# A root apart for tile 0, ScalarE copies for tiles 0 and 1, Wq's magnitude ahead of z of tile 8, in a linear-attention block on eight cores

## The chip, the cores and the metric

The kernel runs on the 8 cores of one Trainium2 chip. Each core runs the same program on its own share of the work and there is no traffic between cores. The time is the device time of the slowest core, in microseconds (us); the median of the runs before is 154.57 us (154.39 to 171.57 over three runs). In the names below PE is TensorE (matmul), DVE is VectorE, ACT is ScalarE, POOL is GpSimd, and SP is SyncE, which issues most DMAs. Each engine runs its own queue of instructions in the order written, and waits on semaphores where it needs another engine's result.

## The reference, cut to what matters

```
xn = layer_norm(x) * norm_g + norm_b                  # x: 2 x 2048 x 512
q, k, v = xn @ Wq + bq, xn @ Wk + bk, xn @ Wv + bv    # 16 heads of 32
q = softmax(q, over a head's 32); k = softmax(k, over the 2048 tokens)
ctx = einsum('bnhd,bnhl->bhdl', k, v);  y = einsum('bnhd,bhdl->bnhl', q, ctx)
scale, shift = split(silu(cond) @ emb_W + emb_b)
h = layer_norm(y) * (1 + scale) + shift               # with its own gain and bias
out = x + cond * (silu(h) @ out_W + out_b)
```

Four cores share a batch. Each computes k and the context over all 2048 tokens of its batch, and q and the output over its own 512.

## The kernel before, in words

Tokens come in 16 tiles of 128, in pairs (one load of 512 KB for a pair), and in four groups of four tiles. Matmuls are made exact enough by splitting an operand into two float16 parts, high and low: weights (`wk`, `wq`, `wo`), the normalised tokens z (`zh`, `zl` in `z16`), the exponentials e, and the silu output. A product is three passes: high x high, high x low, low x high.

**The front.** DVE computes mean and variance of each tile (`stats_x`, `aggregate_x`, L619 and L623, `pair_stats` for two tiles). POOL turns them into 1/sigma and -mean/sigma (`root_x`, L381 to L389; semaphores `x_root`, `x_stat_ready`; the table `ROOTS` counts the calls). ACT makes z in float32 (`make_z`, L446), DVE makes its high half straight from x (`high_z`, L628), POOL subtracts for the low half (`low_z`, L330). Tiles 0 to 3, 6 and 7 are turned by PE (`turn_z`, L998, copied out by ACT, `keep_zT`, L468), the others by a DMA transpose that SP issues (L267). Meanwhile DVE finds the largest magnitude of Wk (`size_part`, L725; `size_weight`), PE spreads it over the partitions with a matmul (`spread_size`, L1080), DVE makes a power of two of it (`scale_weight`), and Wk is split (`high_weight_k` L751, `low_weight` L759).

**K.** `first_group_k` and then `product_k(h, j)` for groups h = 1 to 3 and column blocks j = 0 to 3, 12 matmuls of 512 columns each (L1014). ACT copies a finished block out (`keep_k`, L473) and DVE takes the maximum over its tokens (`column_max`, L642). The loop over (h, j) on DVE also holds, at fixed (h, j), Wq's magnitude, its scale, its low part, the row of biases through Wq (`sum_bias(0)`, L668 to L674) and the front half of the embedding sum (`sum_emb_front`, L681 and L684). PE adds `t_bias` up with a matmul after (3, 1) (`spread_bias(0)`, L1096). With all four groups seen, `finish_max(j)` gives the shift of the exponent.

**q, e and G.** PE makes q of its own four tiles (`product_q`, L986). ACT computes exp of k, 16 pieces n = 4h + j (`exp_k`, L490, and its float16 copy, L495), DVE the low half (`low_e`, L661), SP turns each piece by a DMA transpose (L295). DVE reads q out of PSUM (`keep_q`, L703), takes the maximum of a head (`max_q`, L708), POOL subtracts, ACT exponentiates, DVE sums. PE accumulates G = z^T e group after group (`product_g`, L1065); group h waits for the four transposes of pieces 4h to 4h+3.

**The end.** G times the value weights (L1165), scaled per head, times q gives y (L1188). DVE takes its statistics, POOL the root (`root_y`), ACT and DVE normalise, PE turns (L1194), ACT applies silu (L582), DVE splits (L942, L949), PE multiplies by out_W (L1203, L1210, L1251), DVE adds the residual (L956), SP stores.

## Time and profile before

| what | us |
|---|---|
| median of three runs | 154.57 |
| the profiled execution | 154.08 |
| its span, slowest core (core 4) | 152.3 |
| spans of cores 0 to 7 | 151.7, 150.4, 148.3, 152.0, 152.3, 152.0, 149.4, 151.7 |
| granted clock of cores 0 to 7 | 0.978, 1.000, 1.000, 0.987, 0.978, 0.986, 1.000, 0.989 |
| busy on core 4: PE, DVE, ACT, POOL | 137.4, 116.2, 71.2, 66.8 |

The span is the time from the first to the last instruction of a core; 1.8 us of the execution lie outside it. Busy times tell which engine is most occupied, not which one the end waits for. The clock is the share of full speed that TensorE was granted, as a mean over the span. The views used below are the list of cores, the list of waits of one engine, timelines (start, length, engine, line, operation, output and input, count, and in brackets the idle time before and what ended it), and tables of stretches.

### The profile page before, as it was taken

What the parts mean: (1) busy time and instruction counts of PE and PEld (TensorE: products, weight loads), DVE (VectorE), ACT (ScalarE), POOL (GpSimd) and SP (SyncE); (2) the same over time, 40 slices, a digit from 0 to 9 for tenths busy, and PEclk for the clock granted to TensorE, in tenths of its full rate; (3) what the DMA queues carried; (4) which work ended last, traced back from release to release, by engine and by line L of the source; (5) the groups of instructions that cost most, each with busy time, mean ns of one, the idle gap of its engine ahead of it and who ended that gap; (6) DMA issues with size and microseconds to landing.
All of it is one profiled execution on the core that took longest, in us unless ns stands there. A gap on an engine that the chain in (4) does not pass through costs nothing.

```text
span 152.3 us, 2186 instructions; the slowest of 8 cores (148.3 to 152.3 us)
## 1 busy us (share of the span) xinstructions
PE 137.4 (90%) x761; PEld 79.5 (52%) x761; DVE 116.2 (76%) x233; ACT 71.2 (47%) x123; POOL 66.8 (44%) x87
## 2 busy tenths in 40 slices
PE   0399999899999993899999999999999999978992
PEld 0388889754444441334344444456444567864541
DVE  0589999179899289957798999999994381687692
ACT  3046319794491641049958890109205411158600
POOL 4264795998690000000066993995891000072000
PEclk9999999999999999569999999999999999999999
DMA  3999930956999997432746709640382000000026
GB/s 114 205 330 302 291 145 15 258 149 132 160 278 223 228 327 168 170 127 52 138 78 129 138 0 66 122 92 0 71 167 40 4 0 0 0 0 0 4 79 197
DMA packets 32526, 19.03 MB, mean 125 GB/s; under 512 B 27875, under 2 KB 28163, under 8 KB 32516
## 3 DMA queue, kind: packets, MB, share of 16 engines
q1 hardware_dynamic: 32464, 18.88, 52.5%
q8 instruction: 6, 0.10, 0.3%
q14 instruction: 4, 0.03, 0.1%
q10 hardware_dynamic: 52, 0.02, 0.1%
HBM read 11.03 MB, written 1.05 MB: 79 GB/s over the span
## 4 chain that ended last, share of the span: by engine, by line
PE 56%; DVE 18%; POOL 9%; issue 6%; DMA 5%; ACT 3%; SPq 2%; DVEq 0%; POOLq 0%
PE ps L1065 27%; PE ps L986 7%; DMA x_own<-in_x 5%; PE ps L1014 5%; DVE k_max L642 4%; PE ps L1203 4%; POOL z L330 3%; DVE z L628 3%; PE ps L1188 3%; POOL root L385 3%; DVE bn L619 2%; PE ps L1165 2%; PE ps L1096 2%; DVE wq L759 2%; PE ps L1251 2%
## 5 line engine op out<-in xcount | busy, mean ns | idle before, releaser
L1065 PE MATMUL ps<-zT,z 128*128 128x512 f16 x192 | 42.4, 379 | 0.0
L1014 PE MATMUL ps<-zT,wk 128*128 128x512 f16 (+1 forms) x208 | 41.1, 358 | 0.0
L1014 PEld LDWEIGHTS ps<-zT,wk 128*128 128x128 f16 x208 | 20.8, 101 | 20.0 <-issue 4.0
L1065 PEld LDWEIGHTS ps<-zT,z 128*128 128x128 f16 x192 | 18.7, 98 | 21.5
L330 POOL TENSOR_TENSOR z<-z_sb,z 128x512 f16<-128x512 f32 x16 | 19.0, 1214 | 4.4 <-ACT z_sb L446 4.4
L342 POOL TENSOR_TENSOR x_ring<-x_ring,q_max 128x512 f32<-128x512 f32 x4 | 5.3, 1330 | 33.0 <-DVE q_max L708 33.0
L661 DVE TENSOR_TENSOR raw_c<-z_sb,raw_c 128x512 f16<-128x512 f32 x16 | 15.6, 997 | 1.5 <-ACT raw_c L495 1.3
L473 ACT ACTIVATE kT<-ps,inv_k 128x512 f32<-128x512 f32 x16 | 10.7, 680 | 8.0 <-PE ps L1014 8.0
L642 DVE TENSOR_REDUCE k_max<-kT 128x1 f32<-128x512 f32 x16 | 10.5, 676 | 5.2 <-ACT kT L473 5.1
L490 ACT ACTIVATE z_sb<-kT,m_neg 128x512 f32<-128x512 f32 x16 | 11.4, 710 | 5.9 <-DVE m_neg L655 5.9
L495 ACT ACTIVATE raw_c<-z_sb 128x512 f16<-128x512 f32 x16 | 10.1, 630 | 6.5 <-DMA zT<-raw_c 6.0
L628 DVE TENSOR_SCALAR z<-x_ring,mv,root 128x512 f16<-128x512 f32 x12 | 8.2, 728 | 4.8 <-POOL root L385 4.8
L446 ACT ACTIVATE z_sb<-x_ring,nmr,root 128x512 f32<-128x512 f32 x12 | 9.0, 808 | 4.4 <-POOL nmr L389 4.4
L986 PE MATMUL ps<-wq,zT 128*128 128x512 f16 x48 | 10.7, 379 | 0.0
L468 ACT ACTIVATE zT<-ps 128x1024 f16<-128x1024 f16 x6 | 6.0, 1021 | 8.7 <-PE ps L998 8.7
L425 POOL TENSOR_SCALAR y_half_v<-y_mv 128x1 f32<-128x1 f32 (+1 forms) x3 | 0.7, 235 | 19.2 <-DVE y_mv L925 19.2
L373 POOL TENSOR_SCALAR wv<-wv,cols 128x512 f32<-128x512 f32 x4 | 7.7, 1946 | 2.2 <-DVE t_bias L674 2.2
L1007 PE MATMUL ps<-cols,raw_a 128*128 128x1 f32 x32 | 6.8, 322 | 1.5 <-DVE cols L768 1.5
L986 PEld LDWEIGHTS ps<-wq,zT 128*128 128x128 f16 x48 | 4.6, 98 | 6.0 <-DVE x_ring L703 0.5
L619 DVE BATCH_NORM_STATS2 bn<-x_ring 128x6 f32<-128x512 f32 x12 | 7.6, 678 | 0.0
L1007 PEld LDWEIGHTS ps<-cols,raw_a 128*128 128x128 f32 x32 | 6.7, 296 | 1.7 <-DVE cols L768 1.6
L503 ACT ACTIVATE x_ring<-ps 128x512 f32<-128x512 f32 x4 | 2.3, 596 | 11.1 <-PE ps L1075 11.1
(128 smaller groups left out, 218.2 us busy)
## 6 DMA issues: line engine op xcount, KB each, us to landing
x_ring<-in_x SPq DMA_DIRECT2D x6, 512.0 KB, 10.3
raw_a<-in_Wk SPq DMA_DIRECT2D x4, 256.0 KB, 6.4
raw_b<-in_Wq SPq DMA_DIRECT2D x1, 1024.0 KB, 14.8
raw_c<-in_emb_W SPq DMA_DIRECT2D x1, 1024.0 KB, 6.9
wv<-in_Wv SPq DMA_DIRECT2D x1, 1024.0 KB, 6.6
raw_a<-in_emb_W SPq DMA_DIRECT2D x1, 1024.0 KB, 8.8
raw_b<-in_out_W SPq DMA_DIRECT2D x1, 1024.0 KB, 6.5
out_own<-z_sb SPq DMA_DIRECT2D x3, 256.0 KB, 3.0
```

The lines of the kernel that those rows point to most:

```text
L330: pool.tensor_tensor(zl[:, t, :], z_sb[:, t // 2 % 2, t % 2, :], zh[:, t, :], ALU.subtract).then_inc(S["zl_ready"], 1)
L473: act.activation(kT[:, j, h * W:(h + 1) * W], ps[:, K_BANK + j, :], ACT.Identity, scale=inv_k[:, 0:1]).then_inc(S["k_ready"], 1)
L490: act.activation(ek[:, n % ES, :], kT[:, j, h * W:(h + 1) * W], ACT.Exp, bias=m_neg[:, j:j + 1], accum_out=s_part[:, j, h:h + 1]).then_inc ...
L495: act.activation(eT[:, n % ES, 0, :], ek[:, n % ES, :], ACT.Copy).then_inc(S["eh_ready"], 1)
L619: dve.bn_stats(bn6[:, t % TG, :], x_of(g)[:, u, :]).then_inc(S["x_stats"], 1)
L628: dve.tensor_scalar(zh[:, t, :], x_of(g)[:, t % 2, :], mv[:, t, 0:1], root[:, t:t + 1], ALU.subtract, ALU.mult).then_inc(S["zh_ready"], 1)
L642: dve.tensor_reduce(k_max[:, j, h:h + 1], kT[:, j, h * W:(h + 1) * W], AX.X, ALU.max).then_inc(S["kmax_done"], 1)
L661: dve.tensor_tensor(eT[:, n % ES, 1, :], ek[:, n % ES, :], eT[:, n % ES, 0, :], ALU.subtract).then_inc(S["el_ready"], 1)
L986: last = pe.matmul(ps[:, bank, :], part(j), w[:, s, j, :], start=(n == 0), stop=(n == 3 * C - 1))
L1007: last = pe.matmul(ps[:, BIAS_BANK, j:j + 1], raw_a[:, i, j * P:(j + 1) * P], cols[:, NB + i:NB + i + 1], start=(i == 0 and j == 0), stop= ...
L1014: last = pe.matmul(ps[:, K_BANK + j, first:end], wk[:, s, i, j * P:(j + 1) * P], zT[:, zT_slot(h), sz, i, first:end], start=(begins and i ...
L1065: last = pe.matmul(ps[:, G_BANK + c, :], z[:, t, c * P:(c + 1) * P], e[:, s, t % TG, :], start=(t == 0 and n == 0), stop=(t == 2 * NP - 1 ...
```

## The change

It touches five places. (1) On POOL the root of tile 0 is taken before that of tile 1, and ACT copies z of tiles 0 and 1 to the high half, which DVE computed before. On PE both turns now precede the first `spread_size`, and two of the four columns of k's bias are taken later. (2) On DVE `pair_stats(3)` goes behind the low part of Wk; Wq's magnitude goes ahead of `high_z(4)` and its scale behind it; Wq's low part and `sum_bias(0)` are in the K loop at (1, 1) and (2, 0) instead of (2, 2) and (2, 3); `sum_emb_front` goes behind the fourth `low_e`. (3) On ACT Wq's high part follows `keep_k(1, 0)`. (4) Both halves of emb_W go through one buffer, `raw_a`: the second half is loaded once the first is summed. The third tile of q has a PSUM bank of its own. (5) At the end DVE normalises the first tile of y instead of the second, from mean and root alone, and `turn_q(3)` goes ahead of the products of y.

The diff, cut where a change of a name or of a count repeats:

```diff
+        def q_bank(t):
+            return (T_BANK, T_BANK + 1, BIAS_BANK, T_BANK)[t]
...
                     load_x(7)
-                elif t == 3 * TG - 1:
-                    sp.dma_start(emb_parts[0], chunked(emb_W)[:, 0:C // 2, :]).then_inc(S["emb_front_in"], 16)
-
-            sp.dma_start(wv[:, :, :], chunked(Wv)).then_inc(S["wv_in"], 16)
 
             sp.wait_ge(S["wk_lo"], C)
             sp.wait_ge(S["kb_done"], 1)
-            sp.dma_start(emb_parts[1], chunked(emb_W)[:, C // 2:C, :]).then_inc(S["emb_back_in"], 16)
+            sp.dma_start(emb_part, chunked(emb_W)[:, 0:C // 2, :]).then_inc(S["emb_front_in"], 16)
+            sp.dma_start(wv[:, :, :], chunked(Wv)).then_inc(S["wv_in"], 16)
...
+                if n == C - 1:
+                    sp.wait_ge(S["emb_front_summed"], 1)
+                    sp.dma_start(emb_part, chunked(emb_W)[:, C // 2:C, :]).then_inc(S["emb_back_in"], 16)
...
+            def root_tiles(first, end):
+
+                t = slice(first, end)
+                n = roots_for(first)
+                pool.wait_ge(S["x_aggr"], end)
...
-                pool.tensor_tensor(root[:, t], half_v[:, t], minus_half[:, :].broadcast_to([P, 2 * (end - first)]),
+                pool.tensor_tensor(root[:, t], half_v[:, t], minus_half[:, :].broadcast_to([P, end - first]),
                                    ALU.pow).then_inc(S["x_root"], 1)
                 pool.wait_ge(S["x_root"], n)
                 pool.wait_ge(S["x_step"], 2 * n)
                 pool.tensor_tensor(nmr[:, t], root_t[:, t], root[:, t], ALU.mult).then_inc(S["x_stat_ready"], 1)
...
+            def root_x(first, end):
+                root_tiles(2 * first, 2 * end)
+
+            root_tiles(0, 1)
+            root_tiles(1, 2)
...
-                pool.tensor_scalar(y_root_t[:, t], y_mv[:, t, 0], -1.0, None, ALU.mult).then_inc(S["y_step"], 1)
-                pool.wait_ge(S["y_step"], 2 * n + 1)
+                if n > 0:
+                    pool.tensor_scalar(y_root_t[:, t], y_mv[:, t, 0], -1.0, None, ALU.mult).then_inc(S["y_step"], 1)
+                pool.wait_ge(S["y_step"], 2 * n if n > 0 else 1)
                 pool.tensor_tensor(y_root[:, t], y_half_v[:, t], minus_half[:, :].broadcast_to([P, end - first]),
                                    ALU.pow).then_inc(S["y_root_ready"], 1)
-                pool.wait_ge(S["y_root_ready"], n + 1)
-                pool.wait_ge(S["y_step"], 2 * n + 2)
-                pool.tensor_tensor(y_nmr[:, t], y_root_t[:, t], y_root[:, t], ALU.mult).then_inc(S["ystat_ready"], 1)
+                if n > 0:
+                    pool.wait_ge(S["y_root_ready"], n + 1)
+                    pool.wait_ge(S["y_step"], 2 * n + 1)
+                    pool.tensor_tensor(y_nmr[:, t], y_root_t[:, t], y_root[:, t], ALU.mult).then_inc(S["ystat_ready"], 1)
...
                     act.wait_ge(S["zl_ready"], 2 * NP)
-                    act.wait_ge(S["emb_front_summed"], 1)
...
-            make_z(0)
-            make_z(1)
+            for t in range(2):
+                make_z(t)
+                act.wait_ge(S["z_ready"], t + 1)
+                act.activation(zh[:, t, :], z_sb[:, 0, t, :], ACT.Copy).then_inc(S["zh_ready"], 1)
...
-            for j in range(C):
-                keep_k(1, j)
-                if j in (0, 1):
-                    make_z(12 + 2 * j)
-                    make_z(13 + 2 * j)
-            keep_k(2, 0)
-            keep_k(2, 1)
+            keep_k(1, 0)
             act.wait_ge(S["scale_ready"], 2)
             for i in range(C):
                 high_weight_q(i)
-            keep_k(2, 2)
-            keep_k(2, 3)
+            keep_k(1, 1)
+            make_z(12)
+            make_z(13)
+            keep_k(1, 2)
+            make_z(14)
+            make_z(15)
+            keep_k(1, 3)
+            for j in range(C):
+                keep_k(2, j)
             keep_k(3, 0)
             keep_k(3, 1)
             exp_k(0)
...
-            normalise_y(0)
-            for j in range(C):
-                silu(0, j)
+            silu(0, 0)
+            silu(0, 1)
+            normalise_y(1)
+            silu(0, 2)
+            silu(0, 3)
...
@@ -761,16 +777,14 @@
 
 
             stats_x(0)
+            aggregate_x(0)
             stats_x(1)
-            aggregate_x(0)
             aggregate_x(1)
             dve.wait_ge(S["prm_turned"], 1)
             dve.tensor_copy(cols[:, :], ps[:, SMALL_BANK, PRM_AT:PRM_AT + NR]).then_inc(S["cols_ready"], 1)
             for j in range(C):
                 dve.wait_ge(wk_in[j], 16)
                 size_part(raw_a, j, j + 1)
-                if j == 0:
-                    high_z(0)
             dve.wait_ge(S["const_ready"], 4)
             dve.wait_ge(S["cols_ready"], 1)
             size_weight(0, True)
@@ -781,10 +795,10 @@
...
             dve.wait_ge(S["wk_hi_act"], 1)
             low_weight(wk, raw_a, 0, None, S["wk_lo"], C - 1, C)
+            pair_stats(3)
             high_z(2)
             high_z(3)
             pair_stats(4)
@@ -792,7 +806,11 @@
             dve.wait_ge(S["silu_t_ready"], 1)
             dve.scalar_tensor_tensor(out=silu2[:, :], in0=silu_t[:, :], scalar=1.0, in1=cols[:, CO:CO + C],
                                      op0=ALU.add, op1=ALU.mult).then_inc(S["silu2_ready"], 1)
+            dve.wait_ge(S["wq_in"], 16)
+            size_part(raw_b, 0, C)
+            size_weight(1, True)
             high_z(4)
+            scale_weight(1, inv_q)
             high_z(5)
             pair_stats(6)
 
@@ -807,26 +825,18 @@
...
-                    elif (h, j) == (0, 2):
+                    if (h, j) == (0, 2):
                         dve.wait_ge(S["kb_done"], 1)
                         dve.tensor_tensor(kb_col[:, :], ps[:, BIAS_BANK, 0:C], cols[:, KB:KB + C], ALU.add).then_inc(
                             S["kb_ready"], 1)
-                    elif (h, j) == (2, 1):
-                        scale_weight(1, inv_q)
-                    elif (h, j) == (2, 2):
+                    elif (h, j) == (1, 1):
                         low_weight(wq, raw_b, 1, S["wq_hi"], S["wq_lo"])
-                    elif (h, j) == (2, 3):
+                    elif (h, j) == (2, 0):
                         dve.wait_ge(S["bias_in"], 16)
                         sum_bias(0, raw_b)
-                        sum_emb_front()
 
             low_e(C - 1)
+            sum_emb_front()
             keep_q(0)
             max_q(0)
             keep_q(1)
@@ -924,11 +934,11 @@
...
+            def normalise_first():
+                t = 0
+                dve.wait_ge(S["y_root_ready"], 1)
+                dve.tensor_scalar(n_sb[:, t, :], ps[:, y_bank(t), :], y_mv[:, t, 0:1], y_root[:, t:t + 1], ALU.subtract,
+                                  ALU.mult).then_inc(S["n_dve"], 1)
...
             aggregate_y(0)
             stats_y(1)
             aggregate_y(1)
+            normalise_first()
             stats_y(2)
             stats_y(3)
+            high_s(0)
             aggregate_y(2)
             aggregate_y(3)
-            normalise_second()
-            high_s(0)
...
                 turn_z(2)
                 turn_z(3)
-                pe.wait_ge(wk_in[3], 16)
-                bias_k(3).then_inc(S["kb_done"], 1)
+                pe.wait_ge(wk_in[2], 16)
+                bias_k(2)
                 pe.wait_ge(S["wk_lo"], C)
                 for j in range(C):
                     part_k(0, j, 1, 0, 0, half)
@@ -1042,8 +1050,13 @@
                     part_k(0, j, 0, 0, half, W)
                     part_k(0, j, 0, 1, half, W)
                     part_k(0, j, 1, 0, half, W, ends=True).then_inc(S["k_done"], 1)
-                    if j in (1, 2):
-                        turn_z(5 + j)
+                    if j == 1:
+                        pe.wait_ge(wk_in[3], 16)
+                        bias_k(3).then_inc(S["kb_done"], 1)
+                        turn_z(6)
+                    elif j == 2:
+                        turn_z(7)
+                        spread_size(1)
 
...
-                if t >= 2:
-
-                    pe.wait_ge(S["q_kept"], t - 1)
+                if t == 2:
+
+                    pe.wait_ge(S["bias_ready"], 1)
+                elif t == 3:
+
+                    pe.wait_ge(S["q_kept"], 1)
                 zt = zT_of(t)
-                three(T_BANK + t % 2, lambda j: zt[:, 0, j, :], lambda j: zt[:, 1, j, :], wq, S["q_done"])
+                three(q_bank(t), lambda j: zt[:, 0, j, :], lambda j: zt[:, 1, j, :], wq, S["q_done"])
...
-                    pe.wait_ge(S["q_kept"], t + 3)
+                    pe.wait_ge(S["q_kept"], NT)
...
             turn_z(0)
+            turn_z(1)
             spread_size(0)
-            turn_z(1)
-            pe.wait_ge(wk_in[2], 16)
-            bias_k(2, warming=4)
+            warming_products(12)
             first_group_k()
...
                 for j in range(C):
                     product_k(h, j)
-                    if (h, j) == (2, 1):
-                        spread_size(1)
-                    elif (h, j) == (3, 1):
+                    if (h, j) == (3, 1):
                         spread_bias(0)
...
             turn_q(2)
+            turn_q(3)
             product_y(0)
             product_y(1)
-            turn_q(3)
             product_y(2)
             product_y(3)
...
-                    if t == 1:
+                    if t == 0:
                         pe.wait_ge(S["n_dve"], 1)
                     else:
-                        pe.wait_ge(S["n_act"], max(t, 1))
+                        pe.wait_ge(S["n_act"], t)
```

The order of DVE's instructions in the front, from the statistics of pair 5 to those of pair 6. In the kernel before (`silu` is silu2, L628 is `high_z`):

```order
L619 BN_STATS bn<-x_ring 128x6 x2
L623 BN_AGGR mv<-bn 128x2 x2
L793 SCALAR_TENSOR_TENSOR silu<-silu_t,cols 128x4
L628 TENSOR_SCALAR z<-x_ring,mv,root 128x512 x4
L619 BN_STATS bn<-x_ring 128x6 x2
```

With the change:

```order
L807 SCALAR_TENSOR_TENSOR silu<-silu_t,cols 128x4
L741 TENSOR_REDUCE size_c<-raw_b 128x4
L747 TENSOR_TENSOR size_c<-size_c,cols 128x4
L748 TENSOR_REDUCE stat<-size_c 128x1
L736 TENSOR_SCALAR diag<-ident,stat 128x128
L644 TENSOR_SCALAR z<-x_ring,mv,root 128x512 x2
L754 TENSOR_REDUCE size_all<-ps 128x1
L755 TENSOR_SCALAR pow<-size_all 128x1
L757 TENSOR_SCALAR top_r<-pow 128x1
L762 TENSOR_SCALAR norm_top<-cols,top_r 128x4
L764 TENSOR_SCALAR inv_q<-pow 128x1
L644 TENSOR_SCALAR z<-x_ring,mv,root 128x512 x2
```

Wq's magnitude (one reduction of 2048 elements and three small steps) and its scale (five small steps) now stand between the statistics and z of tiles 8 to 11.

PE's first group of K, from its second half on. Before:

```order
L1014 MATMUL ps<-zT,wk 128x256 x40
L998 MATMUL ps<-ident,z 128x128 x8
L1014 MATMUL ps<-zT,wk 128x256 x12
L998 MATMUL ps<-ident,z 128x128 x8
L1014 MATMUL ps<-zT,wk 128x256 x12
L1014 MATMUL ps<-zT,wk 128x512 x72
L1080 MATMUL ps<-diag,ones 128x128
```

With the change:

```order
L1022 MATMUL ps<-zT,wk 128x256 x40
L1015 MATMUL ps<-cols,raw_a 128x1 x4
L1008 MATMUL ps<-ident,z 128x128 x8
L1022 MATMUL ps<-zT,wk 128x256 x12
L1008 MATMUL ps<-ident,z 128x128 x8
L1096 MATMUL ps<-diag,ones 128x128
L1022 MATMUL ps<-zT,wk 128x256 x12
L1022 MATMUL ps<-zT,wk 128x512 x120
```

The spread of Wq's magnitude, which waits for DVE's `diag`, stood 72 long matmuls further on; now the last quarter of the first group is queued behind it.

DVE where k's exponentials and q meet. Before:

```order
L661 TENSOR_TENSOR raw_c<-z_sb,raw_c 128x512 x2
L703 SCALAR_TENSOR_TENSOR x_ring<-ps,inv_q,qb_row 128x512
L708 TENSOR_REDUCE q_max<-x_ring 128x16
```

With the change:

```order
L677 TENSOR_TENSOR raw_c<-z_sb,raw_c 128x512 x2
L697 TENSOR_SCALAR t_emb<-raw_a,silu 128x1024
L700 SCALAR_TENSOR_TENSOR t_emb<-raw_a,silu,t_emb 128x1024
L719 SCALAR_TENSOR_TENSOR x_ring<-ps,inv_q,qb_row 128x512
L724 TENSOR_REDUCE q_max<-x_ring 128x16
```

The two instructions of `sum_emb_front` left the K loop and stand ahead of the first `keep_q`.

## Rows read from the trace of the kernel before

**Rows 1.** List of cores: span and mean granted clock of two of them.
```profile
core 3: 152.0 us, clock 0.987
core 4: 152.3 us, clock 0.978
```
**Rows 2.** PE's waits on core 4: total, times, longest.
```profile
PE ps L1096 <- DVE t_bias L674: 3.0, 1, 3.0
```
**Rows 3.** Stretch 61.4 to 70.7: busy PE, PEld, DVE, ACT, POOL, clock, DMA; core 4, core 1.
```profile
61.40:70.70 9.30, 9.30 (x27) 3.58 (x28) 6.50 (x18) 3.95 (x8) 0.00 (x0) 0.67 0.46 143
61.40:70.70 9.30, 9.25 (x41) 4.20 (x42) 8.30 (x23) 5.75 (x12) 0.00 (x0) 1.00 0.57 163
```
**Rows 4.** Timeline of PE: start of q on core 4; last two K products and q on core 1.
```profile
70.52 6.20 PE L986 MATMUL ps<-wq,zT 128*128 128x512 f16 x27
...
62.41 5.34 PE L1014 MATMUL ps<-zT,wk 128*128 128x512 f16 x24
67.59 5.34 PE L986 MATMUL ps<-wq,zT 128*128 128x512 f16 x24
```
**Rows 5.** Timeline of DVE on core 4, in the K loop.
```profile
44.94 0.69 DVE L642 TENSOR_REDUCE k_max<-kT 128x1 f32<-128x512 f32 x1
...
54.54 2.73 DVE L759 SCALAR_TENSOR_TENSOR wq<-raw_b,norm_top,wq 128x512 f16<-128x512 f32 x4
...
60.66 0.68 DVE L674 TENSOR_TENSOR t_bias<-t_bias,bias_in_row 1x512 f32<-1x512 f32 x1
...
62.04 1.28 DVE L684 SCALAR_TENSOR_TENSOR t_emb<-raw_c,silu,t_emb 128x1024 f32<-128x1024 f32 x1
```
**Rows 6.** Timeline of DVE in the front: core 4, and core 3's statistics of pair 1.
```profile
11.88 1.29 DVE L619 BATCH_NORM_STATS2 bn<-x_own 128x6 f32<-128x512 f32 x2 [0.16 <-DMA x_own<-in_x]
...
17.81 1.27 DVE L619 BATCH_NORM_STATS2 bn<-x_ring 128x6 f32<-128x512 f32 x2
...
19.21 2.71 DVE L759 SCALAR_TENSOR_TENSOR wk<-raw_a,norm_top,wk 128x512 f16<-128x512 f32 x4
...
22.99 1.00 DVE L628 TENSOR_SCALAR z<-x_ring,mv,root 128x512 f16<-128x512 f32 x2 [0.15 <-POOL root L385]
...
26.71 0.40 DVE L793 SCALAR_TENSOR_TENSOR silu<-silu_t,cols 128x4 f32<-128x4 f32 x1
...
12.85 1.29 DVE L619 BATCH_NORM_STATS2 bn<-x_own 128x6 f32<-128x512 f32 x2 [0.80 <-DMA x_own<-in_x]
```
**Rows 7.** Line L725 on core 4: durations in ns (least, median, most), first and last start.
```profile
L725 DVE TENSOR_REDUCE size_c<-raw_b x3: 1205/1209/2272, 43.7 to 111.2; 128x2 f32<-128x1024 f32 x2, 128x4 f32<-128x2048 f32 x1
```
**Rows 8.** Timeline of PE on core 4, end of the first group.
```profile
28.72 1.47 PE L1014 MATMUL ps<-zT,wk 128*128 128x256 f16 x12
30.03 0.61 PE L998 MATMUL ps<-ident,z 128*128 128x128 f16 x8
30.48 2.88 PE L1014 MATMUL ps<-zT,wk 128*128 128x256 f16 x18
```
**Rows 9.** Timeline of DVE on core 4, fourth `low_e` and `keep_q`.
```profile
74.49 0.69 DVE L661 TENSOR_TENSOR raw_c<-z_sb,raw_c 128x512 f16<-128x512 f32 x1 [0.94 <-ACT raw_c L495]
75.10 0.74 DVE L703 SCALAR_TENSOR_TENSOR x_ring<-ps,inv_q,qb_row 128x512 f32<-128x512 f32 x1
...
78.70 0.75 DVE L703 SCALAR_TENSOR_TENSOR x_ring<-ps,inv_q,qb_row 128x512 f32<-128x512 f32 x1 [0.16 <-PE ps L986]
...
81.29 0.75 DVE L703 SCALAR_TENSOR_TENSOR x_ring<-ps,inv_q,qb_row 128x512 f32<-128x512 f32 x1 [0.52 <-PE ps L986]
```
**Rows 10.** SP's 16 transposes of e: issues in ns, first and last start; time to landing.
```profile
L295 SPq DMA_TRANSPOSE zT<-raw_c x16: 1231/1232/1553, 67.0 to 112.4; - x16
...
DMA to landing us min/median/max: 3.0/3.1/5.3
```
**Rows 11.** Timeline of PE on core 4, at the start of G's last group.
```profile
115.83 1.46 PE L1065 MATMUL ps<-zT,z 128*128 128x512 f16 x6
```
**Rows 12.** Timeline of core 4, first product with out_W.
```profile
137.59 0.59 PE L1203 MATMUL ps<-wo,raw_a 128*128 128x512 f16 x2 [1.19 <-DVE raw_a L942]
```

41 lines of the change are left out of this document (12 added, 29 removed).

## The prediction

> **What bounds the kernel now.** I read first the list of cores. Two levels show in it: cores whose granted clock stayed at 1.000 have shorter spans than the slowest, 152.3 us at 0.978 [rows 1]. PE's waits come next, because PE is busy for 137.4 us of the span. The longest after the start is one of 3.0 us, `spread_bias(0)` on DVE's row of biases [rows 2]. The table of the stretch right behind that wait shows its second cost. Core 4 has 27 matmuls in 61.4 to 70.7 at a mean clock of 0.67, core 1, after the same wait, 41 at 1.00 [rows 3]. Core 4 starts q at 70.52, core 1 at 67.59 [rows 4]: 2.9 us lie in the clock, which was at 1.2 GHz instead of 2.4 for a part of this stretch. So the wait costs 3.0 us everywhere, and 5.9 on the cores that set the time.
>
> DVE's timeline says why the row is late: Wq's low part starts at 54.54, the row is done at 61.34, and the embedding sum runs behind it to 63.3 [rows 5]. From there PE runs without a gap to G's last group, which it starts at 115.83 [rows 11]. The last of the transposes it needs was issued at 112.4; with 3.1 us to landing [rows 10] it is there at 115.5. **That group has 0.3 us to spare**, so whoever makes PE earlier must make DVE's chain as much earlier.
>
> **The change part by part.**
>
> *Front, tiles 0 and 1.* Tile 0's root goes ahead, ACT adds two copies, DVE loses one `high_z`. I cost all of it at nothing: DVE's next step waits for pair 1 of x, which lands at 11.86 (11.88 less nothing but the start) and ended an idle time there [rows 6], and no edit moves that DMA. If the cover went, at most the 1.0 us of two `high_z` would show.
>
> *Wk's low part ahead of `pair_stats(3)`.* It could start at 17.81 instead of 19.21, 1.4 us earlier [rows 6]; PE's second half of the first group follows it. But PE comes back to DVE soon, in the next item.
>
> *Wq's magnitude ahead of z of tile 8.* After Wk's low part (17.8 + 2.7 = 20.5) DVE has: `pair_stats(3)` 1.4, to 21.9, as before; `high_z(2)` 0.9; a wait for the root of pair 3, whose statistics are now there only at 21.9, not at 19.2. Before, DVE waited for that root until 22.99 [rows 6]; I take 23.6, as POOL must do three short steps behind 21.9. Then `high_z(3)` 0.9, two `pair_stats` of 1.4, silu2 0.4 [rows 6], the reduction of 2048 elements 2.27 [rows 7], and 0.7 for three short steps: 23.6 + 0.9 + 2.8 + 0.4 + 2.3 + 0.7 = 30.7. PE's `spread_size(1)` stands ahead of the last quarter of the first group and waits for this. Turn 7 ended at 30.48 before, and that quarter takes as long as the one from 28.72 to 30.03, 1.3 us [rows 8], so the second group began at 31.8. Now: 30.75 + 0.2 + 1.3 = 32.3. The group starts **0.5 us later**; bounds are 0 (if PE's turns are the last) and +1.3 (POOL's root slow). The same `spread_size`, 0.4 with its gaps, leaves (2, 1): net +0.1 at (3, 1).
>
> DVE's work and POOL's short steps meet here, and the wait that ended at 22.99 was one for POOL's root [rows 6]. By the Trainium skill (SBUF — State Buffer, "SBUF: two separate sides") one of the two engines holds the shared port pair for a whole instruction and the other blocks; by that rule the root would come up to 0.9 us later than alone, and the second group up to 0.5 later than I say.
>
> *Bias row.* Now at (1, 1) and (2, 0). The maximum of (1, 1) started at 44.94 before; from the start of Wq's low part to the end of the row were 6.8 us, with one maximum inside [rows 5]; two more maxima, 1.4, stand in between now. 45.6 + 6.8 + 1.4 = 53.8 at the latest. PE is at `spread_bias(0)` at 61.4 - 3.0 = 58.4, so **the 3.0 us go**, with 4.6 to spare. With the pause goes what followed it, **2.9 us** of low clock on core 4. ACT's four parts of Wq and DVE's z of tiles 12 to 15 move by under 1 us, and their users on PE are over 2 us away.
>
> *K's end.* (3, 1) ends at 58.5; the bias adds 0.9, the two last products 5.2 (62.41 to 67.59 on core 1 [rows 4]). q starts at T = 64.6, against 70.52: PE is 5.9 early.
>
> *q and the embedding sum.* DVE's fourth `low_e` started 3.97 behind the start of q (74.49 against 70.52) and `keep_q(0)` 4.58 behind it [rows 4, 9]. The chain of maximum, exponent and copy behind K's last block is the same. But `sum_emb_front` now stands in between: 61.34 to 63.32 is 1.98 us [rows 5]. ACT's copy of the last K block comes behind an exponential, 0.1. So `keep_q(0)` starts at T + 6.7 = 71.3. The third tile of q has its own bank and does not wait; the fourth waits for `keep_q(0)` and starts at T + 7.8, so 0.3 us are left. The second half of emb_W is loaded 16 us before its use.
>
> *G's last group, the new wait.* From `keep_q(0)` (75.10) DVE's chain runs to the last transpose: landing at 115.5, 40.4 us, of which 0.7 were DVE's own waits for q [rows 9, 10], which vanish. It lands at T + 6.7 + 39.7 = T + 46.4. PE needs T + 45.3 (115.83 - 70.52) [rows 4, 11]. **PE waits 1.1 us** where it waited for nothing. G's last group starts at 64.6 + 46.4 = 111.0: of 5.9 us, 4.8 arrive.
>
> *The end.* DVE waits for its root without the product with the mean and normalises the first tile itself; before, PE idled 1.19 us until DVE's first high part, which stood behind the second tile's normalising [rows 12]. Now two statistics stand there instead. I walk it through to a first product 0.6 earlier, of which a later turn takes some back: -0.45.
>
> **Sum.** Core 4: 152.3 - 4.8 - 0.45 = 147.0. All cores now follow the same chain from the landing of pair 1; on core 3 it landed 1.0 us later [rows 6], so it ends at 148.0, and one of eight will be such a core. The execution is 1.8 above its span: 149.8, against 154.08. The profiled execution is 0.5 under the median of 154.57; I leave that out and say **149.7**, 2.8% less than the execution.
>
> **The rivals.**
>
> *No new wait at G's last group.* If DVE catches up (its 40 us hold stretches where POOL blocks it), the full 5.9 arrive: 148.6. Against it stands the 1.98 us put into a chain with 0.3 to spare.
>
> *The clock falls at a new wait.* PE pauses at `spread_size(1)` and at G's last group. Five cores fell to 1.2 GHz after 3.0 us, three with the same wait did not. One fall costs 2.9: 152.6, within 2%. For it: most cores fell. Against: both pauses are near 1 us. By the Trainium skill (TensorE: Matmul & The Clock Gate, "HAM clock gate") the low clock is the default, activity lifts it, and the moment differs from run to run; by that rule the thinner front could also lift it later, which costs nothing while DVE's 30.7 is the last to come.
>
> *Slower: both pauses lose the clock.* Place: behind `spread_size(1)` and in G's last group. Price: 2 x 2.9 on top, 155.5, slower than before. It decides once each pause nears the 3.0 us that made five cores fall. My sum has them at 0.9 and 1.1; both would have to be off by 2.
>
> *The row still comes late.* If ACT's or DVE's queue slips by over 4.6 us at Wq's parts, the pause stays in part: 152 to 154. Wq is asked for at the start of the program, ahead of the sixth pair of x, and I see no cause.
>
> **How the numbers follow.** A measurement of this kernel tells about 2% from no change: 151.5 is the line. Forecast (new wait 0.5 to 2.5 us, front 0 to +1.3) 0.60; no new wait 0.17; one fall of the clock 0.14; late row 0.04; both falls 0.03; 0.02 for what I have not seen. The forecast's own bounds are 148.9 to 151.6 with the cores' spread; the range takes in the case without a wait and stops short of most of the falls: **147.8 to 152.0**. Faster by over 2%: 0.60 x 0.98 + 0.17 + a fifth of the falls, 0.79. Within 2%: 0.18. Slower: 0.03.
>
> **What would show it.** PE's 3.0 us on `t_bias` gone and granted clock 1.00 behind the start of K on all cores; a wait of PE's spread of size on DVE's `diag` near 30 us, about 0.9; the second group from about 32.3; q from 64.6; `keep_q(0)` near 71.3, directly behind two embedding instructions; a wait of about 1 us of PE's L1081 for the transposes, at 110; the spans of the eight cores within 2 us of each other. I am wrong if the clock shows halves behind these waits, or if PE waits for `diag` by 2 us and more.

## The result: 172.26 us against 154.48, by a granted clock of 0.81 on half of the cores

The changed kernel took **172.26 us** in the median (171.38 to 172.55, four runs), the kernel before 154.48 (153.4 to 171.57, four runs). The ratio is 1.116, 95% interval 1.102 to 1.130: slower, where 149.7 and faster was forecast. A ratio here leaves out executions that are outliers of their own kernel, and all six executions of the changed kernel look like this one.

The list of cores of the changed kernel (span, mean granted clock):

```profile
core 0: 148.8 us, clock 0.989
core 1: 149.3 us, clock 0.988
core 2: 148.7 us, clock 1.000
core 3: 148.9 us, clock 0.987
core 4: 169.4 us, clock 0.834
core 5: 169.7 us, clock 0.834
core 6: 170.4 us, clock 0.828
core 7: 170.5 us, clock 0.827
```

Before, the worst cores had 0.978 [rows 1]. Here four cores are where the forecast wanted them within 2 us, and four are 21 us later. The page of core 7 shows when: its rows for PE and its clock, 40 slices of 4.26 us.

```profile
PE   0499998799999999999999999999999999979994
PEclk9999988888888888888888888875888888888888
```

The first five digits are 9 (90% or more), and from the sixth slice to the end the clock is near 0.8; the single 5 is a stretch of 3.4 us at 1.2 GHz on the way. In the main it is no fall to 1.2 GHz: the records of the clock have 0.8125 of 2.4 GHz, 1.95 GHz, and the tables of stretches print 0.81. Core 4, then core 0 (busy PE, PEld, DVE, ACT, POOL, clock, DMA share, GB/s):

```profile
14.00:19.00 5.00, 4.42 (x47) 3.82 (x45) 4.96 (x12) 2.25 (x3) 3.89 (x5) 1.00 1.02 311
19.00:28.00 9.00, 7.88 (x65) 6.83 (x62) 7.90 (x17) 6.24 (x8) 7.37 (x11) 0.81 0.41 122
60.00:110.00 50.00, 50.00 (x190) 20.78 (x189) 39.68 (x57) 23.46 (x49) 23.05 (x12) 0.81 0.64 135
...
60.00:110.00 50.00, 50.00 (x243) 24.16 (x242) 44.98 (x65) 27.33 (x58) 29.83 (x16) 1.00 0.60 127
```

In 60 to 110 us core 4 issues 190 matmuls and core 0 243. The chain of waits says the same in another way: PE's share is 80% of the span, before 56%. Nothing waits more; the products take longer.

The clock's records place the fall at 19.1 to 19.4 us on cores 4 to 7, with no return to the full clock. So the cause lies ahead of 19 us, in the front. There PE's timeline is (core 4, first the kernel before, then the changed one):

```profile
16.36 5.25 PE L1031 MATMUL ps<-zT,wk 128*128 128x256 f16 x32
21.45 1.06 PE L998 MATMUL ps<-ident,z 128*128 128x128 f16 x16
```
```profile
12.85 1.49 PE L1102 MATMUL ps<-ident 128*128 128x128 f16 x12
14.91 3.65 PE L1039 MATMUL ps<-zT,wk 128*128 128x256 f16 x32 [0.58 <-DVE wk L767]
18.40 1.10 PE L1008 MATMUL ps<-ident,z 128*128 128x128 f16 x16
```

Before, the 32 first products of the first group ran from 16.36 to 21.6, about half of them at 1.2 GHz. Now they start 1.45 us earlier and take 3.65 us, all at 2.4 GHz. The 12 warming products in a row and the third part of Wk's bias product, moved behind the group, bring this about. **The prediction never costed this part of the diff.**

**The undisturbed cores** can be held against the forecast step by step. PE and DVE of core 2 of the changed kernel:

```profile
28.09 0.62 PE L1008 MATMUL ps<-ident,z 128*128 128x128 f16 x8 [1.74 <-POOL z L336]
...
32.13 0.49 PE L1096 MATMUL ps<-diag,ones 128*128 128x128 f32 x2 [1.66 <-DVE diag L736]
32.45 3.85 PE L1022 MATMUL ps<-zT,wk 128*128 128x256 f16 x23
...
59.66 1.02 PE L1112 MATMUL ps<-t_bias,ones 128*128 128x512 f32 x2
60.52 5.34 PE L1022 MATMUL ps<-zT,wk 128*128 128x512 f16 x24
65.70 10.52 PE L996 MATMUL ps<-wq,zT 128*128 128x512 f16 x48
...
112.69 5.34 PE L1081 MATMUL ps<-zT,z 128*128 128x512 f16 x24 [1.41 <-DMA zT<-raw_c]
...
133.82 0.59 PE L1216 MATMUL ps<-wo,raw_a 128*128 128x512 f16 x2 [1.02 <-DVE raw_a L952]
```
```profile
22.30 0.97 DVE L644 TENSOR_SCALAR z<-x_ring,mv,root 128x512 f16<-128x512 f32 x2
24.06 1.84 DVE L644 TENSOR_SCALAR z<-x_ring,mv,root 128x512 f16<-128x512 f32 x2 [0.80 <-POOL root L391]
...
29.09 2.27 DVE L741 TENSOR_REDUCE size_c<-raw_b 128x4 f32<-128x2048 f32 x1
...
31.79 0.29 DVE L736 TENSOR_SCALAR diag<-ident,stat 128x128 f32<-128x128 f32 x1
...
71.07 1.29 DVE L700 SCALAR_TENSOR_TENSOR t_emb<-raw_a,silu,t_emb 128x1024 f32<-128x1024 f32 x1
72.27 0.74 DVE L719 SCALAR_TENSOR_TENSOR x_ring<-ps,inv_q,qb_row 128x512 f32<-128x512 f32 x1
```

The second group starts behind the last quarter of the first, at 32.45 + 1.3 = 33.75. The 3.0 us on the row of biases are gone (59.66, no wait), q starts at 65.70, `keep_q(0)` directly behind the embedding sum at 72.27, and PE has its new wait for the transposes, 1.41, at L1081.

The same core of the kernel before warns of something else:

```profile
59.73 1.12 PE L1096 MATMUL ps<-t_bias,ones 128*128 128x512 f32 x2 [3.02 <-DVE t_bias L674]
...
65.88 1.46 PE L986 MATMUL ps<-wq,zT 128*128 128x512 f16 x6
```

It had the full wait, lost no clock behind it, started q at 65.88 and spanned 148.3. Against this core the changed kernel gains nothing (148.7). PE came to that wait at 56.71 (59.73 less 3.02), and now it comes to the same place at 59.66: on this core the wait is gone because PE is as much later, not because the row helped it. The second group started at 30.23 there and starts at 33.77 now. Most of what was to be had lay in the cores that lost clock (151.7 to 152.3), some in core 1, at full clock and 150.4.

### The profile page after: what moved, and what is told of

Same layout as the page of the kernel before. It is cut to its first block, busy times and chain, and to the rows that moved or that the text cites. A ratio compares the mean times of both kernels' runs of the same rounds, so it can differ in the third digit from the quotient of the medians.

```text
span 170.5 us, 2178 instructions; the slowest of 8 cores (148.7 to 170.5 us)
## 1 busy us (share of the span) xinstructions
PE 157.4 (92%) x757; PEld 86.5 (51%) x757; DVE 119.1 (70%) x230; ACT 73.1 (43%) x125; POOL 66.2 (39%) x89
## 4 chain that ended last, share of the span: by engine, by line
PE 80%; DVE 9%; DMA 2%; issue 2%; POOL 2%; ACT 2%; POOLq 0%; DVEq 0%; ACTq 0%
PE ps L1081 30%; PE ps L1022 23%; PE ps L996 7%; PE ps L1216 4%; DVE bn L635 3%; PE ps L1201 3%; PE ps L1178 3%; DMA x_own<-in_x 2%; PE ps L1264 2%; PE ps L1223 2%; DVE z L644 1%; PE ps L1207 1%; DVE size_c L741 1%; DVE wk L775 1%; PE ps L1091 1%
## 5 line engine op out<-in xcount | busy, mean ns | idle before, releaser
L1081 PE MATMUL ps<-zT,z 128*128 128x512 f16 x192 | 52.8, 445 | 0.0
L1022 PE MATMUL ps<-zT,wk 128*128 128x512 f16 (+1 forms) x208 | 46.9, 396 | 0.2 <-DVE wk L775 0.2
L1081 PEld LDWEIGHTS ps<-zT,z 128*128 128x128 f16 x192 | 21.3, 111 | 29.0 <-issue 28.9
L1022 PEld LDWEIGHTS ps<-zT,wk 128*128 128x128 f16 x208 | 22.5, 109 | 23.9 <-issue 22.3
L485 ACT ACTIVATE kT<-ps,inv_k 128x512 f32<-128x512 f32 x16 | 11.0, 686 | 21.7 <-PE ps L1022 21.6
L677 DVE TENSOR_TENSOR raw_c<-z_sb,raw_c 128x512 f16<-128x512 f32 x16 | 15.5, 989 | 1.6 <-ACT raw_c L506 1.3
L996 PE MATMUL ps<-wq,zT 128*128 128x512 f16 x48 | 12.8, 436 | 0.0
L644 DVE TENSOR_SCALAR z<-x_ring,mv,root 128x512 f16<-128x512 f32 x12 | 8.9, 787 | 1.2 <-POOL root L391 1.2
L754 DVE TENSOR_REDUCE size_all<-ps 128x1 f32<-128x128 f32 x4 | 1.2, 291 | 11.7 <-PE ps L1096 11.7
L996 PEld LDWEIGHTS ps<-wq,zT 128*128 128x128 f16 x48 | 5.2, 109 | 7.4 <-issue 7.4
L514 ACT ACTIVATE x_ring<-ps 128x512 f32<-128x512 f32 x4 | 2.2, 597 | 13.8 <-PE ps L1091 13.8
L1216 PE MATMUL ps<-wo,raw_a 128*128 128x512 f16 x24 | 7.2, 436 | 1.0 <-DVE raw_a L952 1.0
L596 ACT ACTIVATE kT<-ps,mod_ab 128x128 f32<-128x128 f32 (+1 forms) x12 | 5.2, 495 | 6.3 <-PE ps L1207 6.2
```

The source lines that it names most:

```text
L485: act.activation(kT[:, j, h * W:(h + 1) * W], ps[:, K_BANK + j, :], ACT.Identity, scale=inv_k[:, 0:1]).then_inc(S["k_ready"], 1)
L644: dve.tensor_scalar(zh[:, t, :], x_of(g)[:, t % 2, :], mv[:, t, 0:1], root[:, t:t + 1], ALU.subtract, ALU.mult).then_inc(S["zh_ready"], 1)
L677: dve.tensor_tensor(eT[:, n % ES, 1, :], ek[:, n % ES, :], eT[:, n % ES, 0, :], ALU.subtract).then_inc(S["el_ready"], 1)
L996: last = pe.matmul(ps[:, bank, :], part(j), w[:, s, j, :], start=(n == 0), stop=(n == 3 * C - 1))
L1022: last = pe.matmul(ps[:, K_BANK + j, first:end], wk[:, s, i, j * P:(j + 1) * P], zT[:, zT_slot(h), sz, i, first:end], start=(begins and i ...
L1081: last = pe.matmul(ps[:, G_BANK + c, :], z[:, t, c * P:(c + 1) * P], e[:, s, t % TG, :], start=(t == 0 and n == 0), stop=(t == 2 * NP - 1 ...
```

## The experiments

**What is counted.** Cores fall in pairs: 0 and 1, 2 and 3, 4 and 5, 6 and 7. In the 202 executions listed by core, 127 of 808 pairs had both cores above 163 us, and in no pair one core alone. So each kernel is given by the pairs that fell, at whatever time, and by PE's first group in its one profiled execution (mean start over the cores; how many of its 32 products took over 350 ns, that is ran at 1.2 GHz; a group is called cold where many did, warm where few did). The pairs of one execution need not be independent. Five jobs ran on five chips, each with runs of the kernel before.

| kernel | job | first group starts | of 32 at 1.2 GHz | pairs fallen | median us |
|---|---|---|---|---|---|
| changed | - | 14.98 | 0.9 | 13 of 24 | 172.26 |
| e1 | 1 | 16.32 | 13.8 | 1 of 24 | 153.89 |
| e2 | 1 | 14.93 | 1.4 | 14 of 24 | 172.39 |
| e3 | 1 | 15.03 | 18.4 | 6 of 16 | 171.25 |
| e4 | 1 | 14.82 | 1.5 | 20 of 32 | 172.23 |
| f1 | 2 | 15.57 | 0.9 | 4 of 40 | 153.18 |
| f2 | 2 | 15.78 | 11.5 | 6 of 40 | 152.63 |
| f3 | 2 | 14.88 | 3.8 | 6 of 16 | 170.91 |
| f4 | 2 | 14.91 | 19.4 | 2 of 16 | 161.38 |
| g1 | 3 | 16.82 | 19.1 | 0 of 16 | 154.10 |
| g2 | 3 | 16.13 | 0.0 | 2 of 44 | 154.62 |
| g3 | 3 | 17.21 | 9.5 | 0 of 48 | 154.45 |
| g4 | 3 | 16.09 | 12.4 | 0 of 48 | 153.93 |
| h1 | 4 | 14.87 | 0.2 | 15 of 16 | 172.57 |
| h2 | 4 | 16.80 | 20.8 | 0 of 16 | 155.42 |
| h3 | 4 | 14.99 | 1.8 | 12 of 16 | 172.71 |
| h4 | 4 | 16.39 | 15.0 | 3 of 24 | 160.26 |
| i1 | 5 | 16.70 | 16.2 | 1 of 24 | 149.86 |
| i2 | 5 | 14.93 | 2.4 | 10 of 16 | 172.40 |

The kernel before (start 16.30, 15.2 products at 1.2 GHz) had 1 of 28, 3 of 76, 1 of 116, 7 of 44 and 0 of 44 pairs in jobs 1 to 5, with medians of 154.02, 154.18, 156.13, 161.15 and 154.09. The chips differ much, so kernels of one job are compared first.

**e1 and e2: only PE's front exchanged.** The theory was that PE's front decides, the rival that it is the pause in K, which gave PE a rest.

```diff
 e1: changed kernel, e2: the reverse on the kernel before
                 turn_z(3)
-                pe.wait_ge(wk_in[2], 16)
-                bias_k(2)
...
             turn_z(0)
+            spread_size(0)
             turn_z(1)
-            spread_size(0)
-            warming_products(12)
+            pe.wait_ge(wk_in[2], 16)
+            bias_k(2, warming=4)
             first_group_k()
```

> The changed kernel, with PE's instructions ahead of and in the first group of K in the order of the kernel before (turn, spread of the size, turn, one bias column set mixed with warming matmuls, then the group). Theory A (the front): the changed front lets all cores start the first group's 256-column matmuls together and at 2.4 GHz (0 to 4 of 32 slow ones per core after, 0 to 24 before), and that makes a part of the chip fall to a granted clock of 0.81. Then this kernel is as rarely slowed as before: most executions near 151, cores at 148 to 150. Theory B (the density behind): PE's missing 3 us pause in the K loop makes the clock fall. Then it is slowed as after: nearly all executions near 172. Theory C (chance: the executions of after happened to fall badly): the kernel before is slowed as often as this one.

> The kernel before, with PE's instructions of the front in the order of the changed kernel (both turns, spread of the size, 12 warming matmuls, the first group, then two bias column sets); root, copies, K loop and end as before. Theory A: nearly all executions slowed, 171 to 175, granted clock about 0.83 on four cores and more. Theory B: as before, 154, slowed in one of four.

Both came out for the front: e1 has 1 of 24 pairs, ratio 0.984 (0.974 to 0.994), cores at 148.2 to 148.9 where nothing fell. e2, which is the kernel before with its pause in K and all else, falls like the changed kernel. In e1 two pairs fell late, for the rest of the run; core 2 of its profile:

```profile
20.00:103.00 83.00, 81.87 (x457) 43.78 (x456) 75.45 (x125) 50.61 (x91) 45.59 (x43) 1.00 0.65 142
103.50:150.00 46.50, 45.14 (x221) 26.46 (x220) 27.36 (x70) 13.23 (x23) 9.75 (x14) 0.81 0.17 40
```

**e3: no warming products. e4: the row of biases late again.**

```diff
 e3
-            warming_products(12)
 e4
-                    elif (h, j) == (1, 1):
+                    elif (h, j) == (2, 2):
                         low_weight(wq, raw_b, 1, S["wq_hi"], S["wq_lo"])
-                    elif (h, j) == (2, 0):
+                    elif (h, j) == (2, 3):
```

> The changed kernel without its 12 warming matmuls. Theory A in its form 'the warming lifts the clock early, together on all cores': the first group starts at 1.2 GHz on most cores, the fall to 0.81 becomes rare, executions near 151 to 152. Theory A in its form 'the group starts early': still slowed, 172. Theory B: still slowed, 172.

> The changed kernel with Wq's low part and the row of biases back at (2, 2) and (2, 3) of DVE's K loop, so that PE waits about 2.5 us for the row after (3, 1) again. Theory B: the pause keeps the clock up, executions near 153.5. Theory A: slowed as after in nearly all executions, near 174; on cores that are not slowed a span of 151 to 152.

e3 still had 6 of 16: warm products are not needed for a fall. e4 had 20 of 32; the six cores that fell in its profiled execution did so at 18.9 to 19.2 us, ahead of any pause in K. It also priced the row's move. The late row costs PE 0.4 us instead of 3.0 (core 6):

```profile
60.16 1.12 PE L1112 MATMUL ps<-t_bias,ones 128*128 128x512 f32 x2 [0.45 <-DVE t_bias L690]
```

Other parts had already removed the rest. Against core 4 of the kernel before, the row is there 1.2 us earlier (60.16, before 61.39) with its two steps at their old places, and PE comes 1.3 us later (59.71, before 58.37). That the earlier row is due to Wq's magnitude having left the K loop is likely and was not tried. Its undisturbed cores end at 149.1 and 149.5.

**f1 to f4: which part of the front.** f1 has 28 warming products in place of 12. f2 has `bias_k(2, warming=4)` with the turns as changed, f3 only the order turn, spread, turn, f4 `bias_k(2)` ahead of the group and no warming.

> The changed kernel with 28 warming products instead of 12, back to back, so that the first K group starts near 16.2 us as before, but at 2.4 GHz. Theory 'early group' (the fall comes where the dense products begin at 14.7 to 15.5 us): few pairs of cores at 0.8125, median near 151 to 154. Theory 'warm group' (it comes where the dense products begin at 2.4 GHz at once, without a cold stretch): half of the pairs as in the changed kernel, median near 172. First look: the group starts within 0.4 us of 16.2.

> The changed kernel with bias_k(2, warming=4) ahead of the first group, as in the kernel before, but the two turns of z side by side ahead of the spread of size, as in the changed one. If the bias products among the warming are what protects (they hold the group back to about 16 us and most of it starts at 1.2 GHz): as e1, 1 or 2 pairs of 24 at 0.8125, median near 152 to 154. If the order of the turns matters: about half of the pairs, median near 172.

> The changed kernel with the order turn, spread, turn of the kernel before, and its 12 warming products. The group would start at 14.7 to 15.5 us, most of it warm. If the order of the turns protects: few pairs at 0.8125, median 151 to 154. If it doesn't: about half of the pairs, median near 172.

> The changed kernel with bias_k(2) ahead of the first group and no warming product: the group starts near 15 us, cold (about 20 of its 32 first products at 1.2 GHz). Theory 'early group': between e3 and the changed kernel, 6 or more pairs of 16 at 0.8125, median near 172. Theory 'warm group': few, median near 151 to 154.

f1 speaks against "warm group" as the whole cause: its group ran at 2.4 GHz, and 4 of 40 pairs fell. PE of core 0, f1 and then e3:

```profile
13.15 2.53 PE L1102 MATMUL ps<-ident 128*128 128x128 f16 x28
15.51 3.66 PE L1039 MATMUL ps<-zT,wk 128*128 128x256 f16 x32
```
```profile
14.85 5.29 PE L1039 MATMUL ps<-zT,wk 128*128 128x256 f16 x32 [1.71 <-DVE wk L767]
```

It missed its start, 15.57 and not 16.2, since 16 more of them added only 1.0 us (28 took 2.53 us, in the changed kernel 12 took 1.49). The order of the turns does not protect (f3, 6 of 16). With the bias products among the warming it was 6 of 40 (f2), and they made the group both later and colder. f4 started early and cold and had 2 of 16, against what "early group" expected of it. With e3 that makes 8 of 32 for early and cold: fewer than for early and warm.

**g1 to g4: late starts.** g1 and g2 part the late start from a start out of a pause.

```diff
 g1
             warming_products(12)
+            pe.wait_ge(S["zh_ready"], 4)
             first_group_k()
 g2
-            warming_products(12)
+            warming_products(44)
```

> The changed kernel, whose PE waits behind the 12 warming products for DVE's second product of z of tile 3 (ACT and DVE are then through with Wk's high part), so that the first group starts near 16.4 us after a pause of about 2 us. Theory 'early group' (what counts is that dense products run before 16 us): 0 to 3 pairs of 24 at 0.8125, median 151 to 154. Theory 'step' (what counts is that full load begins out of a pause, where the kernel before comes to it out of warming and bias products without one): half of the pairs, median near 171.

> The changed kernel with 44 warming products instead of 12: the first group starts at 16 to 17.5 us, at 2.4 GHz, out of no pause. Theory 'early group': fewer slowed pairs than with 28 (4 of 40), 0 to 2 of 24; median 151 to 154. Theory 'warm group': as the changed kernel (13 of 24), which the run with 28 speaks against already. Theory 'step': 0 to 3 pairs.

> The changed kernel with the front of before and 7 warming products by each bias product instead of 4: the group starts 0.7 to 1.3 us later than in e1 (near 17.3 us). If later is safer: 0 or 1 pairs of 40 at 0.8125 and median 151 to 153, ratio to before 0.98. The later start costs nothing as long as the second group waits for DVE's magnitude of Wq: spans of undisturbed cores stay at 148.2 to 149.4.

> The kernel of e1 again (the changed kernel with the front of before), with more rounds: spans of undisturbed cores 148 to 149, 1 or 2 pairs of 40 at 0.8125 for good, median 151.5 to 153.5, ratio of undisturbed runs 0.98 to 0.985.

g3 is e1 with 7 warming products by each bias product, g4 is e1 again. Two of 156 pairs fell, but this chip let the kernel before fall in 1 of 116 only, and the changed kernel itself was not in the job. Its clock was odd in another way, below. The ratios of e1's kernel (0.987, 0.983 to 0.991) and of g1 (0.989) hold there; g3, at 17.21 the latest start of all, lost most of that gain (0.996, 0.991 to 1.000), against its expectation that later costs nothing.

**h1 to h4: the changed kernel as the measure.** h1 is the changed kernel, h2 is g1, both on one chip.

> The changed kernel itself, as the measure for this chip: 10 to 16 of 24 pairs of cores at 0.8125 from 19 us, median near 172. If this chip is one that does not fall at 19 us, 0 to 2 pairs and a median of 151 to 155, and then g1's result says nothing of its late start.

> The kernel of g1 again (first group near 16.4 us, out of a pause of 2 us), beside the changed kernel on the same chip. 'Early group': at most 3 of 24 pairs at 0.8125 where h1 has 10 and more. 'Step' or 'another chip': as many as h1.

This is the clearest pair: **15 of 16 against 0 of 16**, and one line of PE's queue between them. That line made the group later (16.80 against 14.87) and colder (20.8 products of 32 at 1.2 GHz against 0.2). The clock rows of their pages, h1 and then h2, and PE's first group on core 0 of h2:

```profile
PEclk9999888888888888888888888876888888888888
```
```profile
PEclk9999999999999999999999999999999999999999
```
```profile
16.54 3.81 PE L1039 MATMUL ps<-zT,wk 128*128 128x256 f16 x17 [2.60 <-DVE z L644]
```

h2 began its group out of a pause of 2.60 us, so "step" falls. Four of its pairs fell late, to a mean clock of 0.928 to 0.939 and spans of 153.1 to 154.5 us; these the front does not prevent, and by them the median of h2 is 155.42.

h3 and i2 were to tell the early start from the load up to 19 us.

```diff
 h3: i == 2, zl_ready 1; i2: i == 1, zl_ready 2
                         pe.wait_ge(S["wk_hi"], i + 1)
+                        if i == 1:
+                            pe.wait_ge(S["zl_ready"], 2)
```

> The changed kernel, whose first group starts at 14.7 to 15.5 us as in the changed one, but waits ahead of its 17th product for POOL's low part of z of tile 0, done near 17.5 us: 16 products from the early start, a pause of about 1 us, the rest behind it. If the moment of the start decides: as h1. If it is how much PE has done by 19 us: at most 4 of 24 pairs.

> The changed kernel, whose first group starts at 14.7 to 15.5 us as in the changed one, but waits behind its first 8 products for POOL's low part of z of tile 1, near 18.5 us: a pause of about 2.5 us. If the early start itself decides: half or more of the pairs at 0.8125 from 19 us. If it is the load that PE has had by 19 us: at most 3 of 24. The front's end is then 1 us or more later than DVE's magnitude, so undisturbed cores may end at 149 to 151.

**Neither made a pause.** I had read POOL's low parts of tiles 2 and 3, at 16 to 18.5 us, as those of tiles 0 and 1, which were done before. The 32 products ran through in both; i2:

```profile
14.69 3.99 PE L1041 MATMUL ps<-zT,wk 128*128 128x256 f16 x32 [0.57 <-DVE wk L767]
```

So both are the changed kernel again: 12 of 16 pairs on the chip of job 4, 10 of 16 on that of job 5. Their question stays without an experiment; what the kept traces say to it is below.

**h4 and i1: the gain kept.** h4 is e1's kernel, i1 is g1's, each with the embedding sum moved out of the chain behind K:

```diff
+                    elif (h, j) == (2, 2):
+                        sum_emb_front()
...
             low_e(C - 1)
-            sum_emb_front()
             keep_q(0)
```

> The kernel of e1 (the changed kernel with the front of before) with the first half of the embedding sum at (2, 2) of the K loop in place of ahead of keep_q(0). If the sum's 1.98 us are what makes PE wait for G's last transposes (1.4 us on core 2 of the changed kernel), that wait is gone and undisturbed cores end at 147 to 148, 1 us earlier than e1's, median 150 to 151.5. If DVE catches up anyway: spans as e1. Pairs at 0.8125: 1 or 2 of 40 as e1.

> The changed kernel with the first group held back to 16.4 us (as g1) and the first half of the embedding sum at (2, 2) (as h4). Undisturbed cores 146.5 to 148, median 149.5 to 150.5 on a chip without falls, at most 1 of 40 pairs at 0.8125 from 19 us; falls near 100 us may stay, 1 to 3 of 40, each 5 us on its pair. Ratio of undisturbed runs to before 0.970.

Core 2 of h4, DVE, POOL and PE:

```profile
23.91 1.00 DVE L644 TENSOR_SCALAR z<-x_ring,mv,root 128x512 f16<-128x512 f32 x2 [0.80 <-POOL root L391]
...
69.28 0.74 DVE L719 SCALAR_TENSOR_TENSOR x_ring<-ps,inv_q,qb_row 128x512 f32<-128x512 f32 x1
```
```profile
24.48 4.78 POOL L336 TENSOR_TENSOR z<-z_sb,z 128x512 f16<-128x512 f32 x4 [0.34 <-DVE z L644]
```
```profile
31.13 0.49 PE L1097 MATMUL ps<-diag,ones 128*128 128x128 f32 x2 [0.55 <-DVE diag L736]
...
64.70 3.62 PE L997 MATMUL ps<-wq,zT 128*128 128x512 f16 x16
...
110.24 5.34 PE L1082 MATMUL ps<-zT,z 128*128 128x512 f16 x24 [0.28 <-DMA zT<-raw_c]
```

`keep_q(0)` starts 4.58 behind q, as before [rows 4, 9], and the wait for the transposes is 0.28 (0.23 to 0.60 over the eight cores) where e1's kernel, with the sum in the chain, has 1.2 to 1.5 on its six undisturbed cores. Core 0 of e1:

```profile
112.10 2.10 PE L1081 MATMUL ps<-zT,z 128*128 128x512 f16 x9 [1.41 <-DMA zT<-raw_c]
```

The cores of h4 end at 146.2 to 147.4. Its best executions took 149.22 and 149.29. The ratio of h4 is 0.971 (0.965 to 0.977), that of i1 0.971 (0.968 to 0.974), 149.86 us against 154.09. One of i1's six executions fell all the same (171.34), and three of h4's six, on the chip where 5 of 11 of the kernel before did.

**What is shown.** With the group's mean start near 15 us, 90 of 144 pairs fell where it ran warm (changed, e2, e4, f3, h1, h3, i2) and 8 of 32 where it ran cold (e3, f4). With a mean start of 15.5 us or later, 17 of 324 fell, warm or cold, and of the kernel before 12 of 308. **PE's part of the front brings the fall on, and holding the first group back all but removes it**, in jobs 1, 4 and 5 each by itself (1 of 24 against 20 of 32, 0 of 16 against 15, 1 of 24 against 10 of 16); in job 2 it is 10 of 80 against 6 and 2 of 16. In those three jobs the later group is also the colder one. The pairs of kernels that part the two rest on few executions: cold and early against cold and late, 6 of 16 (e3) and 1 of 24 (e1), but 2 of 16 (f4) and 6 of 40 (f2); warm and early against warm and late, 6 of 16 (f3) and 4 of 40 (f1).

The kept traces say more. In the 20 profiled executions there are 80 pairs. In 25 of them both cores had started the whole first group, 32 products, by 19.0 us; 20 of these fell, at 18.4 to 20.1 us. Of the other 55, where the group was later or colder on one core or both, none fell there. Core 0 of the changed kernel is such a case: its neighbour began at 15.52, and neither fell. And the eight pairs of e3 and f4 that fell have mean clocks of 0.846 to 0.854, where the 40 cores whose fall is in a trace have 0.827 to 0.834: by an estimate from the mean (0.8125 from the fall to the end), they fell at some 30 to 37 us, and no trace caught that. So an early group seems to count as far as it is warm, that is, by how much both cores of a pair have done by 19 us. This was found by sorting the traces; no run tried it.

Why it brings the fall on is not settled. In 14 to 19 us DVE is busy for 4.96 of 5.00 us and the DMAs' share is 1.02 (the table above), so the early products meet a busy stretch of the front. Core 0 of the same execution, which did not fall, has nearly the same there (49 matmuls, DVE 4.96, a DMA share of 0.99), so one core's load alone does not decide. No run took DVE's or the DMAs' work away from under them.

By the Trainium skill (TensorE: Matmul & The Clock Gate, "Seeing it yourself") a limiter against peak current takes a whole die to 13/16 of the clock soon after a third core of it runs dense matmuls. The level agrees: 13/16 is 0.8125. The rest differs here: all eight cores ran dense in the kernel before at a clock of 0.978 to 1.000, the fall strikes pairs and not dies, and a kernel with the same work can trip it or not by its first 20 us.

## Why the prediction was wrong, step by step

- *Front, "I cost all of it at nothing".* **This step failed.** It looked at DVE's chain, and there the cover held: pair 1's landing hides the edits. It left out PE's part of the diff, the 12 warming products and the moved bias product. They made PE's dense work start at 14.98 us instead of 16.30, and nearly all of it at 2.4 GHz; the price was 21 us on 13 of 24 pairs, and e2 shows that this part alone brings it to the kernel before (14 of 24).
- *The rivals.* "Both pauses lose the clock" was the right engine and the right sign by the wrong mechanism: its place was behind two waits and its level 1.2 GHz. Its own kind of fall did come, behind a wait that the prediction did not have: PE waits 1.74 us for POOL's part of z at the turn near 28 us, and three of the four undisturbed cores then had 3.4 us at 1.2 GHz. The group's last quarter waits for DVE's `diag` anyway (on core 2, at full clock, for 1.66 us), so these cores ended at 148.8 to 149.3 against 148.7, and it cost next to nothing. A fall to 0.81 had no place in the cases, since no row of the profile shows it. The runs hinted at it: one of the first three took 171.57 us, which the prediction passed over. The like execution of the kernel before in job 1, 170.57 us, had cores 4 and 5 at 0.844 and the others at 0.978 to 1.000: a fall of the same kind, by its mean clock a somewhat later one, and the kernel before has such falls in 4% of its pairs.
- *Wq's magnitude ahead, "0.5 us later", to 32.3.* Mis-sized: 33.75, so 1.95 later than the 31.8 of before. The reduction started at 29.09, not 27.7. POOL's root came 0.46 later than taken. DVE's two z products then took 1.84, not 0.9: the second took 1.38 in place of 0.54. What goes with it is which engine is first. On core 2 of the changed kernel POOL starts its own z at 24.25, ahead of DVE's second product at 24.53; on core 2 of h4 DVE's second starts at 24.37, POOL's at 24.48, and DVE's takes 0.54. It is not the change as such: on core 0 of h4 (POOL 24.36, DVE 24.52) it is 1.39 again, and on core 2 of the kernel before (POOL 22.77, DVE 23.04) too. But in the changed kernel all eight cores have it, in the kernel before one. A wait of DVE for its own mean and variance adds 0.3, and silu2 takes 0.35 less. PE's wait for `diag` was 1.66 on core 2, forecast 0.9. The rule on the shared port that the prediction cites from the Trainium skill (SBUF — State Buffer, "SBUF: two separate sides") had the engines right: the one that starts second is held up. It was applied to POOL's root; what was slowed is DVE's z product.
- *The row of biases, 3.0 us gone.* Right that PE waits no more, on every undisturbed core. But e4 shows that most of it goes without moving the row, and core 2 of the kernel before that on a core without a clock loss nothing was won by it: PE arrives 2.95 us later, and q starts at 65.70 now, 65.88 then.
- *q at 64.6, `keep_q(0)` at T + 6.7, directly behind the sum.* q came 1.1 later, the front's 1.45 less 0.3 in K; `keep_q(0)` at T + 6.6, right.
- *The new wait of 1.1.* 1.41 (1.2 to 1.6), G's last group at 112.69, forecast 111.0: T + 47.0 instead of T + 46.4. Right in mechanism, which h4 confirms, and 0.6 short.
- *The end, -0.45.* From G's last group to the first product with out_W it is 21.13 now and was 21.76 [rows 11, 12]: -0.63 there. Right.
- *Sum.* Core 4 at 147.0 and the worst at 148.0: undisturbed cores ended at 148.5 to 149.4 (one at 150.1), 1.4 to 1.5 late: 1.1 at q, 0.6 at the new wait, less 0.2 at the end. With the 1.8 around the span that is 151, still inside the range. The median is not, because of the clock alone.

## What to carry to other kernels

Cost every engine's part of a diff, and count an earlier or denser start of PE as a change of load, not only as time gained: compare the granted clock of all cores over many executions, since one execution cannot show a rate. Before counting a wait's removal, look for a core that has the wait and is not the slowest; if it ends as early as the forecast of the change, the gain lies elsewhere. And ask when the engine comes to the place now: a wait can vanish because the engine is later. An outlier among the runs before is a mechanism that the kernel already has, and a change can make it the rule.
